# Two-layer graph block: layer 1's column passes split 7, 5 and 4 instead of 6, 5 and 5, with transposes and support product in one PSUM bank

## The edit

Pass 0 of layer 1 has 7 result tiles instead of 6, pass 1 keeps 5 (other ones), pass 2 has 4 instead of 5. The rows are summed in widths of 7, 6 and 3 tiles instead of 6, 7 and 3. Result tile 6 takes the bank that the transposes had; they now share bank 7 with the support product. So each transpose waits for the relu of the support product before it, and in a step of pass 0 TensorE's order is: support product of the next step, four result tiles, transposes of the step after next, the other three tiles. VectorE copies the transpose out behind round_support instead of at the head of its slot. The additions of finished tiles to x (add_x) are dealt out over the passes anew.

```diff
--- before.py
+++ after.py
@@ -36,7 +36,7 @@
 EPS = 1e-5
 RING = 4
 
-CHUNKS = [(0, 6), (6, 5), (11, 5), (0, 8), (8, 8)]
+CHUNKS = [(0, 7), (7, 5), (12, 4), (0, 8), (8, 8)]
 LAYER = [1, 1, 1, 2, 2]
 
 
@@ -50,7 +50,7 @@
          ("a1", X22, 0), ("a1", D1, 1), ("a2", D4, 1), ("a2", D3, 1), ("a1", D2, 1), ("a2", X12, 1), ("a1", X22, 1)]
 PAIRS = 4
 
-SUMMED = [(0, 6), (6, 7), (13, 3)]
+SUMMED = [(0, 7), (7, 6), (13, 3)]
 BANKS = 8
 
 
@@ -128,7 +128,8 @@
         z_scale = sb("z_scale", [P, T])
         z_bias = sb("z_bias", [P, T])
         bank = ctx.enter_context(nc.psum_tensor("bank", [P, BANKS, D], F32))
-        turned = bank[:, 6, :].bitcast(BF16)
+
+        turned = bank[:, 7, :].bitcast(BF16)
         support = bank[:, 7, :]
 
 
@@ -999,8 +1000,6 @@
             def slot0(n, j):
                 static = isinstance(n, int)
                 s = 4 * n + j if static else None
-                if not static or s + 2 < T:
-                    copy_turned(*ahead(n, j, 2))
                 if not static or s + 3 < T:
                     clip_x(*ahead(n, j, 3))
                 if not static or s + 1 < T:
@@ -1010,6 +1009,8 @@
                     round_x(*ahead(n, j, 3))
                 if not static or s + 1 < T:
                     round_support(*ahead(n, j, 1))
+                if not static or s + 2 < T:
+                    copy_turned(*ahead(n, j, 2))
                 if not static or s + 5 < T:
                     stats_x(*ahead(n, j, 5))
 
@@ -1030,13 +1031,12 @@
             clip_x(1, 0)
             split_lo(0, 0, 2)
             round_x(1, 0)
-            moments_x(1, 2)
-            copy_turned(1, 0)
-            aggregate_x(1, 2)
+            stats_x(1, 2)
             split_lo(0, 0, 3)
             clip_support(0, 3)
             clip_x(1, 1)
             round_support(0, 3)
+            copy_turned(1, 0)
             round_x(1, 1)
             stats_x(1, 3)
             with dve.Fori(0, 2) as n:
@@ -1054,6 +1054,7 @@
                 add_x(t)
             split_lo(1, 0, 2)
             add_x(5)
+            add_x(6)
             split_lo(1, 0, 3)
             for j in range(4):
                 split_lo(1, 1, j)
@@ -1088,13 +1089,13 @@
                 nc.vector.tensor_scalar(half_dinv[:, at], dinv[:, at], 0.5, None, ALU.mult).then_inc(halved, 1)
 
             split_lo(2, 0, 0)
-            for t in range(6, 8):
+            for t in range(7, 9):
                 add_x(t)
             split_lo(2, 0, 1)
-            for t in range(8, 10):
+            for t in range(9, 11):
                 add_x(t)
             split_lo(2, 0, 2)
-            add_x(10)
+            add_x(11)
             stats_x1(6, 0)
             split_lo(2, 0, 3)
             stats_x1(7, 1)
@@ -1131,7 +1132,6 @@
 
 
             split_lo(3, 0, 0)
-            add_x(11)
             add_x(12)
             add_x(13)
             add_x(14)
@@ -1325,7 +1325,7 @@
                 t = 4 * n + j
                 pe.wait_ge(xq_ready, t + 1)
                 if not isinstance(n, int) or t >= 1:
-                    pe.wait_ge(xq_t_ready, t)
+                    pe.wait_ge(sup_ready, t)
                 for i in range(KC):
                     last = nc.tensor.transpose(turned[:, i * P:(i + 1) * P], xq[:, j % 2, i * P:(i + 1) * P], ident[:])
                 last.then_inc(turned_ready, 1)
@@ -1333,8 +1333,6 @@
             def support_product(n, j, second_half=False):
                 t = 4 * n + j
                 pe.wait_ge(xq_t_ready, t + 1)
-                if not isinstance(n, int) or t >= 1:
-                    pe.wait_ge(sup_ready, t)
                 for i in range(KC):
                     if second_half and i == HALF:
                         pe.wait_ge(wgt_done, 1)
@@ -1399,20 +1397,16 @@
             def slot0(n, j, last=False):
                 static = isinstance(n, int)
                 s = 4 * n + j if static else None
-                step(0, 4 * n + j, j % 2, last=last)
+                if not static or s + 1 < T:
+                    support_product(*ahead(n, j, 1))
+                step(0, 4 * n + j, j % 2, first=(static and s == 0), last=last, part=(0, 4))
                 if not static or s + 2 < T:
-                    support_product(*ahead(n, j, 2))
-                if not static or s + 3 < T:
-                    transpose_x(*ahead(n, j, 3))
-
-
-            support_product(0, 1)
-            for k in range(2):
-                step(0, k, k, first=(k == 0), part=(0, 4))
-                transpose_x(0, k + 2)
-                step(0, k, k, first=(k == 0), part=(4, CHUNKS[0][1]))
-                support_product(0, k + 2)
-            transpose_x(1, 0)
+                    transpose_x(*ahead(n, j, 2))
+                step(0, 4 * n + j, j % 2, first=(static and s == 0), last=last, part=(4, CHUNKS[0][1]))
+
+
+            for s in range(2):
+                slot0(0, s)
             with pe.Fori(0, 2) as n:
                 for j in range(4):
                     slot0(*ahead(n, j, 2))
```

## The program it belongs to

```python
def layer_0(h, adj):                       # _L0_gnn_ref
    weight_q = weight_quant((w - mean(w)) / std(w, ddof=1), wgt_alpha, 3 bits)
    h = round(min(h / act_alpha, 1) * 15) / 15 * act_alpha
    support = relu((h / act_delta) @ (weight_q / wgt_delta) * act_delta * wgt_delta)
    support_q = round(min(support / act_alpha2, 1) * 15) / 15 * act_alpha2
    return adj @ support_q                 # up to scale factors that cancel

def layer_1(h, A):                         # _L1_gnn_ref
    S = (A + A.T) * 0.5 + eye
    dinv = rowsum(S) ** -0.5
    return C2 @ (dinv[:, None] * S * dinv[None, :]) @ h      # C2 = A = adj here

h = max(layernorm(x), 0);  x = x + layer_0(h, adj)
h = max(layernorm(x), 0);  x = x + layer_1(h, adj)
```

## Baseline

| | |
|---|---|
| median of 3 executions | 489.54 us (489.24 to 489.81) |
| the profiled execution | 488.7 us, span 486.9 us |
| busy: TensorE / VectorE / ScalarE / GpSimd | 476.3 (98%) / 349.3 (72%) / 245.8 (50%) / 86.9 us (18%) |
| chain that ended last | PE 92%, DMA 3%, DVE 1%, POOL 1%, ACT 1% |
| its longest lines | L1370 (layers 1 and 2) 60%, L1455 (last stage) 28%, L1341 (support product) 2% |
| granted clock of TensorE | 0.992 of full speed over the span |

### Its profile

The page is one execution under the profiler, slowest core; times in us unless marked ns, Lnnn a source line. Parts: engine busy times, 40 slices in busy tenths (PEclk is TensorE's granted clock), DMA queues, the critical chain, the costliest instruction groups (busy, mean ns, idle before and its releaser), DMA issues.

```text
span 486.9 us, 6517 instructions
## 1 busy us (share of the span) xinstructions
PE 476.3 (98%) x2113; PEld 378.7 (78%) x2119; DVE 349.3 (72%) x495; ACT 245.8 (50%) x388; POOL 86.9 (18%) x155
## 2 busy tenths in 40 slices
PE   5999999999999999999999999999999999999996
PEld 2466667878888888888888888888888888887885
DVE  5889886556878986565667774539978968747784
ACT  3687786776589645641132222116676333344430
POOL 3664530022320130000000000002600200700300
PEclk8899999999999999999999999999999999999999
DMA  8968568999999456555665566646993797999954
GB/s 260 353 207 312 193 202 238 292 365 274 301 328 302 173 193 209 202 173 185 208 207 176 177 210 204 221 141 161 209 256 105 200 255 256 215 247 322 273 112 153
DMA packets 45687, 110.40 MB, mean 227 GB/s; under 512 B 4192, under 2 KB 6240, under 8 KB 45664
## 3 DMA queue, kind: packets, MB, share of 16 engines
q1 hardware_dynamic: 38992, 97.27, 60.3%
q0 software_dynamic: 6528, 12.58, 14.5%
q10 hardware_dynamic: 144, 0.26, 0.1%
HBM read 105.91 MB, written 4.19 MB: 226 GB/s over the span
## 4 chain that ended last, share of the span: by engine, by line
PE 92%; DMA 3%; DVE 1%; POOL 1%; ACT 1%; issue 0%; SPq 0%; DVEq 0%; ACTq 0%; POOLq 0%
PE bank L1370 60%; PE bank L1455 28%; PE bank L1341 2%; DMA stage_a<-in_adj_t 2%; PE bank L1381 2%; DMA wgt<-in_weight 1%; PE bank L1330 1%; DVE w_lo L930 1%; ACT w_hi L638 0%; POOL w_lo L464 0%; SPq L310 0%; DVE bn L785 0%; POOL rstd L438 0%; DVE wst L962 0%; ACT sup L564 0%
## 5 line engine op out<-in xcount | busy, mean ns | idle before, releaser
L1370 PE MATMUL bank<-moving,w_hi 128*128 (+1 forms) x768 | 259.6, 392 | 0.5 <-DVEq L857 0.5
L1370 PE MATMUL bank<-moving,w_lo 128*128 (+1 forms) x512 | 199.6, 390 | 0.0
L1370 PEld LDWEIGHTS bank<-moving,w_hi 128*128 128x128 f32 x768 | 144.2, 188 | 33.4 <-issue 1.0
L851 DVE TENSOR_TENSOR w_lo<-stage_t,w_hi 128x640 fp32r<-128x640 f32 (+2 forms) x76 | 76.6, 1007 | 82.4 <-ACT w_hi L587 82.0
L587 ACT ACTIVATE w_hi<-stage_t 128x640 fp32r<-128x640 f32 (+2 forms) x78 | 68.8, 881 | 125.6 <-PE bank L1370 122.8
L1370 PEld LDWEIGHTS bank<-moving,w_lo 128*128 128x128 f32 x512 | 96.2, 188 | 18.7
L1455 PE MATMUL bank<-w_hi,moving 128*128 128x512 f32 x304 | 93.8, 390 | 0.1
L1455 PEld LDWEIGHTS bank<-w_hi,moving 128*128 128x128 f32 x304 | 56.8, 188 | 12.6 <-DVE w_lo L930 1.0
L1455 PE MATMUL bank<-w_lo,moving 128*128 128x512 f32 x152 | 59.2, 389 | 0.0
L1455 PE MATMUL bank<-third_hi,moving 128*128 128x512 f32 x144 | 44.3, 389 | 0.0
L494 POOL DMA_DIRECT2D stage_a<-in_adj_t x8 | 9.9, 1242 | 181.4 <-DMA stage_a<-in_adj_t 157.6
(11 more groups left out here) (120 smaller groups left out, 452.4 us busy)
## 6 DMA issues: line engine op xcount, KB each, us to landing
stage_t<-in_adj_t SPq DMA_DIRECT2D x38, 512.0 KB, 3.8
stage_a<-in_adj SPq DMA_DIRECT2D x30, 512.0 KB, 4.8
stage_a<-in_adj_t SPq DMA_DIRECT2D x28, 512.0 KB, 8.3
stage_t<-in_adj_t SPq DMA_DIRECT2D x32, 320.0 KB, 4.9
stage_a<-in_adj SPq DMA_DIRECT2D x16, 448.0 KB, 5.5
stage_t<-in_adj_t SPq DMA_DIRECT2D x16, 384.0 KB, 5.6
stage_a<-in_adj SPq DMA_DIRECT2D x16, 384.0 KB, 5.2
stage_t<-in_adj_t POOLq DMA_DIRECT2D x12, 512.0 KB, 12.6
```

What stands on the lines that cost most here:

```text
L851: nc.vector.tensor_tensor(w_lo[:, j % 2, first:cols], from_transpose(c, n, j)[:, first:cols], w_hi[:, j % 2, first:cols].bitcast(F32), ALU ...
L1370: mm = nc.tensor.matmul(bank[:, t % BANKS, :], w[:, i * P:(i + 1) * P], mov, start=(first and m == 0), stop=(last and m == len(passes) - 1))
```

## A guess before measuring

The prediction took TensorE to bound the kernel, at 0.228 us a product. Its terms, -0.3 (start), +1.7 (pass 2), +0.5 (head of pass 1) and +0.2 (head of pass 2), summed to +2.1 us: 491.6 us, range 490.0 to 493.2.

## On the chip

Change in run time: +1.2%.

The changed kernel takes 495.48 us (median of 4 executions, 494.67 to 497.51); the kernel before took 489.39 us beside it (488.77 to 489.81). The ratio is 1.0125, with a 95% interval of 1.0097 to 1.0154: slower by 4.7 to 7.5 us, most likely 6.1. The forecast was 491.6 us and a range up to 493.2, so the direction was right and the size too small by a factor of three.

What follows compares the result with a forecast made beforehand.

Steps and rivals of the forecast that it cites:

- splitting the columns otherwise saves nothing by itself: Whole kernel: product, transpose and support product counts unchanged, products 0.228 us apart; only stalls can come or go.
- nothing but engines decides the length of the short pass: Pass 2: two steps shrink to 3.65 us on TensorE, against about 4.2 us on ScalarE; no term for loads.
- ScalarE falls behind in the last eight steps, +1.7 us: Pass 2: ScalarE 0.55 us over TensorE per pair, 2.2 us over four pairs; double-buffered weights absorb about 0.5.
- the add for the reused bank holds TensorE at the head of pass 1, +0.5 us: Pass 1, last tile: bank 3's add_x ends at about 2.3 us, where TensorE arrives at 1.8; +0.5 us.
- the head of pass 2 costs 0.2 us: Pass 2, head: a w_lo and two adds take about 2.0 us against a step of 1.82; +0.2 us.
- pass 0 has room and the start gains 0.3 us: Pass 0: steps grow to 14 products, eight cover the relu wait; two more fill the start's w_lo waits, about -0.3 us.

## Afterwards

### Why the prediction fell short

The main cause of the 6.1 us is the shortened last pass of layer 1. It should have become 7.3 us shorter and became 2.6 us shorter: by the traces it lost 4.7 us, and nearly half of that is waiting for loads, which the forecast did not cost at all. ("Lost" means longer than before, after allowing 0.228 us for each product that a pass gained or gave up.) With the passes put back to 6, 5 and 5 tiles, and only the shared bank and the new order kept, the kernel took 491.6 us, so about 3.9 of the 6.1 us go with the new split.

**That splitting the columns otherwise saves nothing by itself: right.** The products are as many as before and follow one another at the same distance; passes 3 and 4 took 174.25 and 174.37 us.

**That nothing but engines decides the length of the short pass: wrong, and the step that failed.** The sum for pass 2 had ScalarE and VectorE against TensorE, and no term for the loads, although the DMA engines were 97% busy there before. A ring of four buffers gives a load four steps of lead: 9.1 us at 2.28 us a step, 7.3 us at 1.82, less the 1.5 us of the split and the w_lo that free the buffer. In the same pass 512 KB loads for layer 2 go through the same queue. Behind two of them the load for step 6 took 7.4 us to land and came 1.1 us too late; the next took 8.4 us. With those loads cut to an eighth of their columns the loads landed in 4.9 us (median), ScalarE waited for none, the last pass of layer 1 became 2.25 us shorter, and the kernel took 493.5 instead of 495.5 us. The Trainium skill, page "DMA: Bandwidth & Descriptors", section "Queues, rings and completion order", says that each DMA engine consumes its descriptors in ring order; the trace agrees: the two early loads, issued at 131.38 and 131.85 us, landed 5.6 and 6.8 us later, and the load issued 0.6 us behind the second landed after both, 7.4 us from its issue. With the small early loads no 256 KB load there took over 5.0 us. No run separates the wait in the queue from the sharing of the DMA engines.

**That ScalarE falls behind in the last eight steps, +1.7 us: the mechanism is right, and the size about right once no load is late.** With the early loads cut, a pair of steps took ScalarE 4.09 us (4.2 forecast, 3.65 needed), and the eight steps 16.5 us instead of 14.6, 1.9 us lost. Moving four of its operations (scale_q) into the next pass as well then brought the pair to about 3.85 us and the pass down by 0.9 us; by the medians (493.5 and 492.7 us) that was worth 0.8 us, with intervals that overlap. Moved alone, with the loads still late, they bought nothing: 496.7 us.

**That the add for the reused bank holds TensorE at the head of pass 1, +0.5 us: the mechanism is right, the term was half of what it cost.** The add stood behind a w_lo that begins 0.86 us after the split_hi before it, and it ended about 2.35 us after that split began (2.3 forecast). TensorE was there at 1.56 us, not at 1.8, and went on 0.85 us late. In all pass 1 lost 1.15 us. With the add ahead of that w_lo the trace shows pass 1 within 0.1 us of the kernel before, and the kernel took 494.5 us.

**That the head of pass 2 costs 0.2 us: too small.** With the early loads cut, from the split of step 1 to that of step 8 went 13.6 us, where seven steps of products take 12.8: 0.8 us. The steps with two adds on VectorE, which the forecast had in mind, took 1.81 and 1.89 us against 1.82; more went in steps in which VectorE has statistics beside w_lo (2.01, 2.17 and 2.00 us), and the forecast had left those out. This is read from the trace; no run took it away.

**That pass 0 has room and the start gains 0.3 us: wrong.** The forecast let the longer step cover the wait of the transposes for the relu before them, as they now share a bank with the support product. The second transposes wait 0.9 us for the first relu; the first product of the layer still came 0.25 us earlier, but pass 0 lost 1.1 us, 0.85 of it by the first product of step 5. GpSimd's w_lo is waited for 0.7 us instead of 0.5, and around steps 2 and 3 a transpose and a support product come 0.4 and 0.3 us late, behind a relu and a copy. The forecast had looked at the steady steps, where it does fit: from step 5 to step 13 a step takes 4.42 us, as much as the 3.98 of before and two products. This loss is not in every execution: in the trace with the early loads cut, a change that acts only in a later pass, GpSimd's w_lo was in time, step 0 took 4.42 us instead of 5.61, and pass 0 ended at 90.5 us, which is where the kernel before would end it with the added products and no further wait. With the passes put back to 6, 5 and 5 and the bank still shared pass 0 lost 2.9 us. That the price falls with more products behind the transposes is read from these traces and not tested by itself.

The terms as measured are 0.85 (start and pass 0), 1.15 (pass 1), 2.25 (loads) and 2.4 (the rest of pass 2): 6.65 us, against 6.1 between the medians. The forecast had -0.3, +0.5, nothing and +1.9 for them. They are read from one execution of each kernel, and the one of the changed kernel was itself 2.0 us above the median. Open remains the last stage, which was 2.0 us longer in it. There TensorE waited 1.2 us for a w_lo behind a load that took 13.1 us to land. Of the seven traces of the changed kernel and its variants four have such a wait, of 1.2 to 1.5 us, and a last stage 1.1 to 2.0 us longer than before; three have neither. What decides this, and how much of the 6.1 us lies there, no run shows.

### What to carry to other kernels

A stage whose loads run through a fixed ring has a lead of (buffers x step time); whoever shortens the step shortens the lead. Compare it with the measured time to landing in that stage plus the work that frees the buffer (here 7.4 + 1.5 us against 7.3), and look at what else goes through the same queue. Moving work from a late stage to an early one pays only if the late stage was bound by that work: cost every engine and the queue at the new step time, since side work that had room in a long step becomes the limit in a short one. Where two delays follow one another in a stage, taking away the second alone shows nothing.

### What the runs showed of the hardware

A load of 256 KB needed much longer behind large ones: 7.1 us in the median (7.4 and 8.4 for the two that ScalarE waited for) beside early loads of 512 KB that landed in 5.6 to 7.9 us, and 4.9 us beside early loads of 64 KB, with the DMA engines 94% and 91% busy in that stretch. Whether its place in the queue or the shared engines made it late was not separated.
